# Loads of stacked query and key rows: which dimension stands outermost in the DMA, and how many DMAs there are

### What is the reference?

```
scores = einsum('bqhd,bkhd->bhqk', qh, kh) / sqrt(d)   # d = 8
attn   = softmax(scores, axis=-1)
out    = einsum('bhqk,bkhd->bqhd', attn, vh)
```

### What was edited?

The order of the 72 rows changes from (query part, key part) blocks with the dimension innermost, where the repeat stands outermost in the load, to one where it does not. `Qs`: three DMAs, each 24 rows from a source of 8 (dimension) x 3 (part) rows. `Ks`: one DMA for each group instead of three, from a source of 24 rows x 3 repeats. `Kc`: one DMA instead of nine, 24 rows x 3 repeats; for that its rows are padded from 77 to 96 (`LP`) positions all the way from the split, so that a row is contiguous. The padding of `kcf` is zeroed once by DVE at the start. TensorE's waits count accordingly.

```diff
 def q_rows(u, n):
-    sp.dma_start(Qs[u][0:MROW, :, :].rearrange("p h n -> p (h n)"),
-                 q_scr[n].rearrange("i (d h) n -> (i d) (h n)", d=D).unsqueeze(0)
-                 .to_broadcast([NPART, NPART * D, NH * TU])).then_inc(q_in[n], 16)
+    for j in range(NPART):
+        sp.dma_start(Qs[u][NPART * D * j:NPART * D * (j + 1), :, :].rearrange("p h n -> p (h n)"),
+                     q_scr[n].rearrange("i (d h) n -> d i (h n)", d=D)).then_inc(q_in[n], 16)
 def k_rows(b, g):
-    for j in range(NPART):
-        sp.dma_start(Ks[b][NPART * D * j:NPART * D * (j + 1), g * HG:(g + 1) * HG, :]
-                     .rearrange("p h n -> p (h n)"),
-                     k_scr[b, j].rearrange("(d h) n -> d (h n)", d=D)[:, g * HG * T:(g + 1) * HG * T]
-                     .unsqueeze(0).to_broadcast([NPART, D, HG * T])).then_inc(k_in[NG * b + g], 16)
+    sp.dma_start(Ks[b][0:MROW, g * HG:(g + 1) * HG, :].rearrange("p h n -> p (h n)"),
+                 k_scr[b].rearrange("j (d h) n -> (j d) (h n)", d=D)[:, g * HG * T:(g + 1) * HG * T]
+                 .unsqueeze(1).to_broadcast([NPART * D, NPART, HG * T])).then_inc(k_in[NG * b + g], 16)
 def restack_context():
...
-    for row in range(0, MROW, D):
-        sp.dma_start(Kc[row:row + D, :, :, 0:L].rearrange("p h b n -> p (h b) n"),
-                     kc_scr[row // (NPART * D)].rearrange("(d h) (b n) -> d (h b) n", d=D,
-                                                          b=B)).then_inc(kc_in, 16)
+    sp.dma_start(Kc[0:MROW, :, :, :].rearrange("p h b n -> p (h b n)"),
+                 kc_scr.rearrange("j (d h) n -> (j d) (h n)", d=D).unsqueeze(1)
+                 .to_broadcast([NPART * D, NPART, NH * B * LP])).then_inc(kc_in, 16)
...
-kcf = sb("kcf", [P, B * L])
-kc_rest = sb("kc_rest", [P, B * L])
-kc_parts = sb("kc_parts", [P, NPART, B * L], BF16)
+kcf = sb("kcf", [P, B, LP])
+kc_rest = sb("kc_rest", [P, B, LP])
+kc_parts = sb("kc_parts", [P, NPART, B, LP], BF16)
...
+own(nc.vector.memset(kcf[:, :, L:LP], 0.0))
...
-pe.wait_ge(q_in[u], 16)
+pe.wait_ge(q_in[u], 16 * NPART)
...
-pe.wait_ge(q_in[NU + u], 16)
+pe.wait_ge(q_in[NU + u], 16 * NPART)
-pe.wait_ge(k_in[NG * b + first // GROUP_MAX], 16 * NPART)
+pe.wait_ge(k_in[NG * b + first // GROUP_MAX], 16)
-pe.wait_ge(kc_in, 16 * MROW // D)
+pe.wait_ge(kc_in, 16)
```

More of the change, by code:

```diff
@@ L181, in mixed_expert_attention_kernel @@
         k_scr = nc.dram_tensor("k_scr", (B, NPART, P, T), BF16, kind="Internal").ap()
-        kc_scr = nc.dram_tensor("kc_scr", (NPART, P, B * L), BF16, kind="Internal").ap()
+        kc_scr = nc.dram_tensor("kc_scr", (NPART, P, B * LP), BF16, kind="Internal").ap()
         ps = ctx.enter_context(nc.psum_tensor("ps", [P, 8, T], F32))
@@ L533, in restack_context @@
                 sp.wait_ge(kc_split, 1)
-                sp.dma_start(kc_scr.rearrange("i p n -> p i n"), kc_parts[:, :, :]).then_inc(kc_out, 16)
+                sp.dma_start(kc_scr.rearrange("i p n -> p i n"), kc_parts[:, :, :, :].rearrange("p i b n -> p i (b n)")).then_inc(kc_out, 16)
                 sp.wait_ge(kc_out, 16)
-                for row in range(0, MROW, D):
-                    sp.dma_start(Kc[row:row + D, :, :, 0:L].rearrange("p h b n -> p (h b) n"),
-                                 kc_scr[row // (NPART * D)].rearrange("(d h) (b n) -> d (h b) n", d=D,
-                                                                      b=B)).then_inc(kc_in, 16)
+                sp.dma_start(Kc[0:MROW, :, :, :].rearrange("p h b n -> p (h b n)"),
+                             kc_scr.rearrange("j (d h) n -> (j d) (h n)", d=D).unsqueeze(1)
+                             .to_broadcast([NPART * D, NPART, NH * B * LP])).then_inc(kc_in, 16)
             for stage, n in STAGES:
@@ L970, in folded_weights @@
                                                                ALU.add))
-                keep("kTc", lambda: nc.vector.tensor_scalar(kcf[:, :], ps[:, con_bank("kTc"), 0:B * L], col("kv_k"),
-                                                            None, ALU.add))
+                keep("kTc", lambda: nc.vector.tensor_scalar(kcf[:, :, 0:L], bank_of("kTc", B, L), col("kv_k"), None,
+                                                            ALU.add))
                 keep("Vc", *[
@@ L976, in folded_weights @@
                         ps[0:L, con_bank("Vc"), b * C:(b + 1) * C].rearrange("p (h d) -> p h d", d=D)) for b in range(B)])
[L978 to L982, removed]
+                own(nc.vector.tensor_copy(kc_parts[:, 0, :, :], kcf[:, :, :]))
+                own(nc.vector.tensor_tensor(kc_rest[:, :, :], kcf[:, :, :], kc_parts[:, 0, :, :], ALU.subtract))
+                own(nc.vector.tensor_copy(kc_parts[:, 1, :, :], kc_rest[:, :, :]))
+                tell(nc.vector.tensor_tensor(kc_parts[:, 2, :, :], kc_rest[:, :, :], kc_parts[:, 1, :, :],
+                                             ALU.subtract), kc_split, 1)
             def gate_sum(b):
```

### What did one profiled run look like?

How to read it: one execution, slowest core, us unless ns; L and a number is a source line. 1 busy time by engine, 2 the same in 40 slices (tenths; PEclk the granted TensorE clock), 3 DMA queues, 4 the chain that set the end, 5 groups by cost and what they waited for, 6 DMA issues and landing times.

```text
span 368.0 us, 4789 instructions
## 1 busy us (share of the span) xinstructions
PE 287.4 (78%) x1794; PEld 157.7 (43%) x1802; DVE 190.7 (52%) x469; ACT 143.5 (39%) x191; POOL 43.7 (12%) x54
## 2 busy tenths in 40 slices
PE   3799897971877997989779998799787496718767
PEld 2675483560114343344333344444443343516446
DVE  6632266582979466586846468555232233304330
ACT  1223225420005474455524376137567044440641
POOL 2100607050001160000000010020010001100120
PEclk9999999996556699698965599657899559675978
DMA  7992000212124031110100002000001000010000
GB/s 240 300 126 33 0 0 0 87 67 90 80 53 22 1 91 73 82 79 26 60 29 3 1 2 79 10 3 2 2 17 51 37 3 2 21 64 3 16 1 29
DMA packets 13458, 17.34 MB, mean 47 GB/s; under 512 B 4380, under 2 KB 11548, under 8 KB 12444
## 3 DMA queue, kind: packets, MB, share of 16 engines
q1 hardware_dynamic: 13016, 16.85, 15.9%
q10 hardware_dynamic: 420, 0.20, 0.2%
HBM read 13.84 MB, written 3.00 MB: 46 GB/s over the span
## 4 chain that ended last, share of the span: by engine, by line
PE 55%; DVE 16%; DMA 14%; issue 8%; ACT 5%; SPq 1%; POOL 1%; DVEq 0%; ACTq 0%; POOLq 0%
PE ps L1163 49%; DMA Qs<-q_scr 7%; DMA Qs<-max_rows 6%; DVE neg_max L1042 4%; DVE normed L857 3%; PE ps L1418 2%; PE ps L1191 2%; DVE neg_max L1050 1%; DVE stats L841 1%; ACT pv_sb L769 1%; PE ps L1363 1%; ACT region L760 1%; DMA x_sb<-in_x 1%; ACT max_rows L747 1%; PE ps L1429 1%
## 5 line engine op out<-in xcount | busy, mean ns | idle before, releaser
L760 ACT ACTIVATE region<-ps 128x1024 f32<-128x1024 f32 (+1 forms) x80 | 81.3, 1023 | 80.7 <-PE ps L1163 79.8
L1042 DVE TENSOR_REDUCE neg_max<-ps 128x1 f32<-128x512 f32 x128 | 85.9, 689 | 49.7 <-PE ps L1163 47.2
L1163 PE MATMUL ps<-k_room,Qs 96*128 96x512 bf16 x128 | 61.8, 490 | 14.4 <-DMA Qs<-q_scr 9.4
L1163 PE MATMUL ps<-Qs,k_room 96*128 96x256 bf16 x256 | 49.3, 327 | 5.7 <-DMA Qs<-max_rows 5.7
L1163 PE MATMUL ps<-region,V 128*32 128x256 f32 x512 | 49.5, 472 | 4.2 <-ACT pv_sb L769 2.4
L577 POOL TENSOR_TENSOR rstd<-var_eps,minus_half 128x2 f32<-128x2 f32 (+1 forms) x12 | 9.7, 810 | 258.8 <-DVE var_eps L846 258.8
L1163 PEld LDWEIGHTS ps<-k_room,Qs 96*128 96x128 bf16 x128 | 13.5, 107 | 55.4 <-DVE neg_max L1042 32.9
L1163 PEld LDWEIGHTS ps<-Qs,k_room 96*128 96x128 bf16 x256 | 28.7, 115 | 19.8 <-DMA Qs<-max_rows 6.5
L1163 PE MATMUL ps<-Kc,Qs 72*128 72x77 bf16 x128 | 12.7, 257 | 18.2 <-issue 11.6
L1050 DVE TENSOR_REDUCE neg_max<-ps 128x4 f32<-128x308 f32 x32 | 14.1, 474 | 23.8 <-PE ps L1163 22.6
L747 ACT ACTIVATE max_rows<-ps 24x256 bf16<-24x256 bf16 (+1 forms) x12 | 4.5, 374 | 48.2 <-PE ps L1363 48.2
(11 more groups left out here) (157 smaller groups left out, 347.3 us busy)
## 6 DMA issues: line engine op xcount, KB each, us to landing
Qs<-q_scr SPq DMA_DIRECT2D x8, 576.0 KB
k_room<-k_scr SPq DMA_DIRECT2D x12, 192.0 KB
q_scr<-q_parts SPq DMA_DIRECT2D x8, 192.0 KB, 2.0
region<-in_w_hidden SPq DMA_DIRECT2D x1, 1344.0 KB, 8.2
w_attn<-in_w_attn SPq DMA_DIRECT2D x1, 896.0 KB, 13.9
k_room<-in_pad SPq DMA_DIRECT2D x2, 384.0 KB
Qs<-in_pad SPq DMA_DIRECT2D x4, 192.0 KB
k_scr<-k_parts SPq DMA_DIRECT2D x2, 384.0 KB, 2.6
```

The source lines that it names most:

```text
L760: nc.scalar.activation(probs[0:rows_, s % UNITS, CT * pr:CT * (pr + 1), :], ps[0:rows_, bank:bank + 2, :].rearrange("p a (j n) -> p (a j) ...
L1042: nc.vector.tensor_reduce(neg_max[:, b, t, h:h + 1], ps[:, MAX0 + turn % 2, :], axis=AX, op=ALU.max, negate=True).then_inc(max_read, 1)
L1163: return nc.tensor.matmul(out, lhsT, rhs, start=start, stop=stop)
```

### How long did it take before?

| | |
|---|---|
| runs | 358.2, 358.11, 353.29 us, median 358.11 us |
| profiled execution, span | 368.0 us; no time of its own is listed beside the span |
| mean granted TensorE clock | 0.810 |
| busy | PE 287.4 us, weight loads 157.7, DVE 190.7, ACT 143.5, POOL 43.7 |
| DMA | 17.34 MB in 13458 packets, SyncE's queue (q1) 16.85 MB, ACT's queue (q10) 0.20 MB |

### What did the forecast say?

Half the chain was TensorE's own work, 13% stacked-query and maxima loads. Waits of 22.8 us and clock of 9.5 us made 32.3 us off the 368.0 us span; 0.912 times 358.11 gave 327 us, range 308 to 347.

### Faster or slower?

New time over old: 0.940, so faster.

The changed kernel took 335.7 us in the median of four runs (333.3 to 337.38), the kernel before 358.15 us on the same chip. The ratio is 0.940, 95% interval 0.930 to 0.950: faster, and inside the range. The direction came as forecast, and so did the loads' spreading over more engines; the gain was 22.4 us instead of 31.

What follows compares the result with a forecast made beforehand.

Steps and rivals of the forecast that it cites:

- The number of engines goes with the outermost dimension: Loads of stacked rows run on three of sixteen DMA engines because a repeat of 3 stands outermost; the change spreads them.
- The new price of a load: A unit's queries: 8 engines at 27 GB/s, 219 GB/s, landing 4.7 us after first issue (bounds 3.4 to 6.5), before 9.7.
- the 200 and more that I named as a sign: Stretches with loads of stacked rows should show over 200 GB/s, with a DMA share of 0.5 or more.
- My bound of 132: Slow bound for the query loads: the padding loads' 132 GB/s, which gives a landing after 6.5 us.
- First maxima: At the first maxima DVE's idle 6.60 us goes, less 0.5 for the wider context-key split: gain 6.1 us.
- Loads of maxima: TensorE's three waits for 12 KB maxima loads behind bulk: second and third go whole, first by half, gain 4.8 us.
- Three DMAs in a row: The cross queries' three loads overlap their landings, so one 2.0 us landing is counted; the cited rule would give 8.7 us.
- The clock: TensorE's stretches at clock 0.50 partly return to full clock once waits go: 9.5 us, bounds nothing to 25.4.
- The short stretch: Clock 0.50 from 146.4 to 153.2, after a wait for maxima: price 2.7 us, of which 2.0 counted as gain.
- all three long stretches: Clock 0.50 from 187.4, 231.8 and 286.4, beginning with cross maxima: prices 9.4, 8.1 and 5.2 us, a third (7.5) counted.
- the first rival: Waits alone bring the clock down, so it stays up without them: 25.4 us of clock regained, 310 us; chance 15%.
- Carrying the ratio over: The profiled span's ratio, 335.7 / 368.0 = 0.912, applied to the median of 358.11 us, gives 327 us.

Runs made afterwards that it cites:

- The hold: Changed kernel, with the second sequence's key and query loads issued only after the third load of maxima has landed: 328.67 us, and 328.29 us when repeated.
- the 72-row load: Changed kernel, with cross queries in one load of 72 rows, repeat of 3 inside, and context keys in three loads of 24 rows: 333.22 us, ratio 0.933.

### Why was the prediction right, and where it was off?

**The number of engines goes with the outermost dimension: right.** The DMA share rose from 0.19 to between 0.48 and 0.65, and undoing the change in one place brought the old waits back there.

**The new price of a load: too low.** I multiplied eight engines by the 27 GB/s that each had when three worked. An engine's rate was not a constant: eight gave 20 each, ten or eleven gave 14 to 19, and the total lay between 151 and 187 GB/s, so the 200 and more that I named as a sign did not come. My bound of 132, from the padding, was the nearer row: there 15 engines (0.93 x 16) carried 9 each, if in small pieces, so a busier set of engines need not move more. Hence 6.2 us to landing, not 4.7, and 3.70 us left in the last unit where I had 2.4, with 0.45 left where I had none: 10.2 us gained for 11.9.

**First maxima: right.** 6.6 us gained for 6.1; the split cost next to nothing.

**Loads of maxima: the step that failed.** I reckoned that a shorter bulk would be gone sooner, and counted +4.8 us. For the fourth and the fifth load this held. For the third the bulk was still there, and I halved its wait, where it more than tripled. SyncE's first issue of that bulk, in the kernel before and in the changed one:

```profile
135.95 2.26 SPq L504 DMA_DIRECT2D k_room<-k_scr  x3
126.78 0.79 SPq L503 DMA_DIRECT2D k_room<-k_scr  x1
```

The load of maxima follows 3.7 us later in both (139.63 and 130.47), so it does not come at another time; what differs is the bulk, whose pieces now last nearly twice as long. Result -0.8 us, 5.6 less than counted. The hold shows what the step is worth when it is put right: 7 to 9 us, 4.4 of them the wait itself.

**Three DMAs in a row: right to count one landing.** Of the rule that I cited from the Trainium skill (DMA: Bandwidth & Descriptors, Rules for kernel authors) this trace shows little: three loads are landed and used 6.2 us after the first issue, one load after 5.8, not 8.7. The stretch that I set against the rule could not show it, since its 2 us at 82 GB/s are less than one load of 192 KB; the 72-row load shows it. By the rule the cross queries would have gained 3.5 us (9.66, 10.26 and 9.64 less 8.7 each), not the 2.9 that I wrote.

**The clock: two thirds of what I counted, for a reason that I only half had.** The waits account for 16.0 of the 22.4 us, so about 6 us are left for the clock in the medians, where I had 9.5 on the longer span. The short stretch, of which I counted 2.0, stayed: TensorE is 5.91 us busy at 0.50 there. The mean clock went from 0.841 (median of 25 executions of before in the experiments) to 0.873 (ten of after). The work of all three long stretches of the earlier trace rows is at 0.92 or more in the first profile, which looks like the first rival; but the second profile of the same kernel has three stretches of some 14 us again. So how much of it comes back in one execution is chance. The Trainium skill's rule that waits for DMA between bursts throw the clock back (TensorE: Matmul & The Clock Gate, HAM oscillation) agrees with the 0.50 around the end of the wait of 6.45 us, and does not cover the hold's 13.6 us at 0.51, ahead of which no such wait stands. The rival's 310 us did not come, even with the hold.

**Carrying the ratio over.** The profiled execution of before had a clock of 0.810; 25 later executions lie between 0.821 and 0.863, with spans from 362.8 to 348.9 us. It was an extreme draw, which no row at hand could tell but the 2.8% that it was longer. That is why the profiles differ by 36.5 us and the medians by 22.4. Of the 8.7 us by which the forecast missed, 6.8 are waits (22.8 counted, 16.0 found), so the clock was off by about 2 us.

Left open: what fixes the loads' total between 151 and 187 GB/s (the number of engines, of DMAs, and the target's 24 or 72 rows were varied, and the last did not give the same twice; the pieces of 8 KB into one row were not varied), and what decides from one execution to the next whether cross maxima run at 1.00 or 0.50.

### What carries over to other kernels?

Spreading a load over more DMA engines is worth it where an engine waits for that very load; take its new rate from the nearest load that is already spread, not from engines times the rate of one. Ask of each small DMA on another queue what it will stand behind: a spread bulk lets it in later, and holding the bulk back until it has landed cost a wait of 1 to 2 us here and gave the best version (328.3 and 328.7 us). Before a profile's clock is made a term of a sum, compare its time with the median: 0.04 of mean clock was 12.7 us here, with the same waits.

### What did the runs show that I had not expected?

- The rate of one DMA engine fell from 27 to 20 and to 14 GB/s as three, eight and eleven worked on loads of stacked rows; the weights, on 128 rows, had all sixteen at 26 (412 GB/s).
- The same 12 KB took 2.3 us alone, 8.1 us behind bulk on three engines and 11.8 us behind the same bulk on ten.
- Three DMA issues took 1.10 us where source and target had the same 24 rows, and 2.06 us where the source was split in 8 x 3 rows.
- The kernel before, unchanged, ran between 348.9 and 362.8 us of span in 25 executions; the shorter ones had the higher mean clock (0.863 against 0.821).
